# Attention with a mixture of experts on one core: the output projection in three passes of halves, and the tail's exponentials made once

**Profiler page.** How to read it: one execution, slowest core, us unless ns; L and a number is a source line. 1 busy time by engine, 2 the same in 40 slices (tenths; PEclk the granted TensorE clock), 3 DMA queues, 4 the chain that set the end, 5 groups by cost and what they waited for, 6 DMA issues and landing times.

```text
span 1346.7 us, 41783 instructions
## 1 busy us (share of the span) xinstructions
PE 1310.6 (97%) x17363; PEld 860.3 (64%) x17363; DVE 1190.6 (88%) x2143; ACT 1204.7 (89%) x1918; POOL 1156.1 (86%) x1189
## 2 busy tenths in 40 slices
PE   6999999999999999999999999999999999999997
PEld 3777656666666666666666666666666666666665
DVE  6698898988999898989898898989898999989885
ACT  6877789989999999998999999998999899989987
POOL 4889889888989799988989798979988898979867
PEclk9999999999999999999999999999999999999999
DMA  5101112120203021211202030202121120203101
GB/s 190 47 12 44 28 35 52 26 60 18 69 12 74 3 54 33 49 37 27 60 21 64 16 72 10 70 7 51 36 48 37 26 62 18 68 13 71 33 2 33
DMA packets 38876, 56.82 MB, mean 42 GB/s; under 512 B 9184, under 2 KB 20864, under 8 KB 38016
## 3 DMA queue, kind: packets, MB, share of 16 engines
q1 hardware_dynamic: 38688, 54.16, 16.1%
HBM read 11.01 MB, written 1.05 MB: 9 GB/s over the span
## 4 chain that ended last, share of the span: by engine, by line
PE 66%; ACT 12%; DVE 9%; POOL 6%; issue 4%; DMA 1%; SPq 1%; POOLq 0%; ACTq 0%; DVEq 0%
PE ps_s L677 12%; PE ps_s L678 12%; PE ps_a L489 11%; PE ps_o L705 6%; PE ps_o L704 6%; PE ps_o L702 6%; ACT ph L878 5%; DVE max_p L1035 3%; POOL pl L1335 3%; ACT ps_s L889 3%; ACT pf L886 2%; PE ps_a L512 2%; DVE pl L1179 2%; DVE turn L1046 2%; PE ps_h L464 1%
## 5 line engine op out<-in xcount | busy, mean ns | idle before, releaser
L1335 POOL TENSOR_TENSOR pl<-pf,ph 128x512 f16<-128x512 f32 x640 | 731.9, 1163 | 105.9 <-ACT pf L886 102.6
L1035 DVE TENSOR_REDUCE max_p<-ps_a 128x1 f32<-128x512 f32 x1016 | 684.2, 683 | 85.2 <-PE ps_a L489 72.6
L878 ACT ACTIVATE ph<-ps_s 128x1024 f16<-128x1024 f32 x512 | 530.0, 1035 | 74.8 <-PE ps_s L678 68.1
L702 PE MATMUL ps_o<-v,ph 128*128 128x65 f16 x4096 | 447.1, 192 | 3.1 <-POOL pl L1335 2.2
L704 PE MATMUL ps_o<-v,ph 128*128 128x64 f16 x4096 | 447.6, 193 | 0.0
L705 PE MATMUL ps_o<-v,pl 128*128 128x65 f16 x4096 | 446.3, 192 | 0.0
L702 PEld LDWEIGHTS ps_o<-v,ph 128*128 128x128 f16 x4096 | 380.6, 97 | 69.1 <-POOL pl L1335 3.2
L704 PEld LDWEIGHTS ps_o<-v,ph 128*128 128x128 f16 x4096 | 376.6, 97 | 69.0 <-issue 0.3
L677 PE MATMUL ps_s<-qm,km 128*128 128x512 f16 x1024 | 387.8, 379 | 11.2 <-DVE pl L1179 9.8
L678 PE MATMUL ps_s<-qm,km 66*128 66x512 f16 x1024 | 389.8, 381 | 0.0
L489 PE MATMUL ps_a<-km,qm 128*128 128x512 f16 x1016 | 385.6, 380 | 0.2 <-DVE max_p L1035 0.2
(11 more groups left out here) (198 smaller groups left out, 1388.2 us busy)
## 6 DMA issues: line engine op xcount, KB each, us to landing
swapped<-turn SPq DMA_DIRECT2D x256, 64.0 KB, 2.1
km<-qk_hi SPq DMA_DIRECT2D x32, 128.0 KB, 2.3
qm<-qk_hi SPq DMA_DIRECT2D x32, 128.0 KB, 2.4
qm<-qk_lo SPq DMA_DIRECT2D x32, 128.0 KB, 2.4
km<-qk_hi SPq DMA_DIRECT2D x64, 64.0 KB, 2.0
qm<-qk_hi SPq DMA_DIRECT2D x16, 256.0 KB, 3.5
km<-qk_lo SPq DMA_DIRECT2D x16, 256.0 KB, 4.1
w_sb<-w SPq DMA_DIRECT2D x2, 1024.0 KB, 8.5
```

Source lines behind the costliest of these rows:

```text
L702: mm(dst[:, 0:OW], ph[:, L % 4, c], v_sb[a][:, kt, 0:OW], start=(kt == 0 and qt == 0), stop=False, skip_group_check=True)
L878: nc.scalar.activation(ph[:, L % 4, :].rearrange("p (i q) -> p i q", i=2), ps_s[:, L % 2, :, :], ACT.Exp, scale=SCALE)\
L1035: V.tensor_reduce(max_p[:, U % 2, qt, kc:kc + 1], src, AX.X, ALU.max).then_inc(aux_free, 1)
L1335: G.tensor_tensor(pl[:, L % 4, c], pf[:, n % PF, :], ph[:, L % 4, c], ALU.subtract).then_inc(pl_pool, 1)
```

**Starting point.**

- median of 3 runs: 1347.66 us
- the profiled execution: its time, its span: 1348.5 us, 1346.7 us
- TensorE, VectorE, ScalarE, GpSimd busy: 97%, 88%, 89%, 86%
- granted TensorE clock, mean: 0.996
- L512, the output projection, on TensorE: 256 records, 32 projections: 36.3 us
- L507, the transpositions ahead of it: 128 records, 32 times 4: 20.2 us, 0.63 us for 4
- L1035, maxima on VectorE: 1016: 683 ns each
- L1179, low halves on VectorE: 384: 682 ns each
- L1335, low halves on GpSimd: 640: 1163 ns each
- L878, wide exponential on ScalarE: 512: 1035 ns each
- L886 and L889, exponentials of 512 columns: 640 and 384: 610 and 622 ns each

**Computes.**

```python
xn = layernorm(x)
q, k, v = split(xn @ w_qkv.T)                     # to 16 heads of 64
q = q * cos + rotate_half(q) * sin + fenc         # the same for k
attn = softmax((q @ k.T) * 64 ** -0.5)            # 2048 x 2048 for each head
s = concat_heads(attn @ v) @ w_out.T + b_out      # 1024 -> 128
g = silu(ffn(xn))                                 # 64 routed experts (top 8) and 2 shared ones
return x + s * g
```

**Modification.** For the pairs before the last, the output projection is turned round: the weights of the pair, split into a high and a low half by GpSimd (`split_out`, once a pair), are the stationary operand, and the turned output of 512 tokens, split into halves by ScalarE (`ot_hi`) and VectorE (`ot_lo`), is the moving one. Three products of 512 columns (high by high, low by high, high by low) give the sum with the output's dimension on partitions, and `s_acc` is kept that way. In the last pair the sums of each chunk are transposed once (`turn_s`, units 1 to 4), scaled, and given the bias; gate and input follow in units 2, 3 and 6 (`OUT_AT`), and the last pair's own projection stays as it was (`turn_last`, `out_last`), with its two closing steps now for all four chunks. The input is loaded again in unit 1 in place of unit 4.

In the last 13 steps (`tail`) no wide exponential is made. ScalarE makes the first tile's in place in float32, from which VectorE takes both halves (a copy, then the subtraction), and the second tile's in float16 and float32; every tail step is `shared`, so GpSimd has one tile of it.

```diff
+TAIL = PAIR_STEPS - 2 * STEPS + MAX_AT + LEAD - 1
+
+
+def tail(L, g):
+
+    return g == PAIRS - 1 and L >= TAIL
+
+
+def shared(L, g):
 
     step = L % (NQ * STEPS)
-    return step < 16 or step % 2 == 0
-
-
-def dve_tiles(L):
-
-    return sum(shared(i) for i in range(L))
-
-
-def pool_tiles(L):
-    return 2 * L - dve_tiles(L)
-
-
-PAIR_DVE = dve_tiles(PAIR_STEPS)
-PAIR_POOL = pool_tiles(PAIR_STEPS)
+    return step < 16 or step % 2 == 0 or tail(L, g)
...
-        out.append(("turn_o", (U - 1) % NQ))
+        out.append(("turn_last" if last else "turn_o", (U - 1) % NQ))
+    if last and 1 <= U <= NQ and s == 4:
+        out.append(("turn_s", U - 1))
     if U > NQ and s == 6:
-        out.append(("out_proj", (U - 1) % NQ))
+        out.append(("out_last" if last else "out_proj", (U - 1) % NQ))
...
+OUT_AT = {(2, 3): [(0, 0)], (3, 1): [(1, 0)], (3, 3): [(0, 1)], (3, 5): [(1, 1)], (3, 7): [(0, 2)], (6, 1): [(1, 2)]}
...
+                elif kind == "turn_s":
+                    pe.wait_ge(aux_free, on_dve(SUMMED[k]))
+                    for i in range(QT):
+                        last = nc.tensor.transpose(dst[:, i * P:(i + 1) * P], s_acc[:, QT * it[1] + i, :], eye_sb[:])
+                elif kind == "out_proj":
+                    pe.wait_ge(aux_free, on_dve(turned))
+                    pe.wait_ge(wo_split, g + 1)
+                    last = mm3(dst, wo_hi[:], wo_lo[:], ot_hi[:], ot_lo[:])
+                elif kind in ("turn_o", "turn_last"):
...
-                nc.scalar.activation(ph[:, L % 4, :].rearrange("p (i q) -> p i q", i=2), ps_s[:, L % 2, :, :], ACT.Exp, scale=SCALE)\
-                    .then_inc(exp_high, 1)
+                if tail(L, g):
+                    nc.scalar.activation(ps_s[:, L % 2, 0, :], ps_s[:, L % 2, 0, :], ACT.Exp, scale=SCALE).then_inc(exp_dve, 1)
+                    nc.scalar.activation(ph[:, L % 4, QC:], ps_s[:, L % 2, 1, :], ACT.Exp, scale=SCALE).then_inc(exp_high, 1)
+                else:
+                    nc.scalar.activation(ph[:, L % 4, :].rearrange("p (i q) -> p i q", i=2), ps_s[:, L % 2, :, :], ACT.Exp, scale=SCALE)\
+                        .then_inc(exp_high, 1)
...
+                if shared(L, g) and not tail(L, g):
                     act.wait_ge(exp_high, L + 1 + PAIR_STEPS * g)
...
+            def high_turned(k):
+
+                act.wait_ge(aux_ready, k + 1)
+                nc.scalar.activation(ot_hi[:], aux_bank(k), ACT.Copy).then_inc(ot_high, 1)
...
+                elif kind == "turn_o":
+                    dve.wait_ge(ot_high, HIGHS[k + 1])
+                    V.tensor_tensor(ot_lo[:], src, ot_hi[:].bitcast(F32), ALU.subtract).then_inc(aux_free, 1)
                 elif kind == "out_proj":
+                    sums = s_acc[:, QT * it[1]:QT * it[1] + QT, :].rearrange("p t d -> p (t d)")
+                    if g == 0:
+                        V.tensor_copy(sums, src).then_inc(aux_free, 1)
+                    else:
+                        V.tensor_tensor(sums, src, sums, ALU.add).then_inc(aux_free, 1)
+                elif kind == "turn_s":
                     t = slice(QT * it[1], QT * it[1] + QT)
-                    src = src.rearrange("p (t d) -> p t d", t=QT)
-                    if g == PAIRS - 1 and it[1] >= NQ - 2:
-                        last_pair(it[1], k)
-                    elif g == 0:
-                        V.tensor_copy(s_acc[:, t, :], src).then_inc(aux_free, 1)
-                    else:
-                        V.tensor_tensor(s_acc[:, t, :], src, s_acc[:, t, :], ALU.add).then_inc(aux_free, 1)
+                    V.scalar_tensor_tensor(out=s_acc[:, t, :], in0=src.rearrange("p (t d) -> p t d", t=QT), scalar=wmax[:, 2:3],
+                                           in1=bout_sb[:].unsqueeze(1).to_broadcast([P, QT, D]),
+                                           op0=ALU.mult, op1=ALU.add).then_inc(aux_free, 1)
+                elif kind == "out_last":
+                    last_pair(it[1], k)
...
+                    if tail(L, g):
+                        V.tensor_copy(ph[:, L % 4, 0:QC], ps_s[:, L % 2, 0, :]).then_inc(ph_dve, 1)
+                        dve.wait_ge(ph_dve, L - TAIL + 1)
                     V.tensor_tensor(pl[:, L % 4, 0:QC], ps_s[:, L % 2, 0, :], ph[:, L % 4, 0:QC], ALU.subtract).then_inc(pl_dve, 1)
...
-                    if last and NQ < U < UNITS - 1 and s == STEPS - 1:
-                        finish(U - 1 - NQ, k)
-                    if last and U == UNITS - 1 and s == 2:
-                        dve.wait_ge(aux_free, on_dve(k))
-                        bias_out(NQ - 2)
-                        gate_out(NQ - 2)
-                    if last and U == UNITS - 1 and s == 3:
-                        bias_out(NQ - 1)
+                    if last and (U, s) in OUT_AT:
+                        for part, c in OUT_AT[U, s]:
+                            dve.wait_ge(aux_free, on_dve(k))
+                            (gate_out, add_out)[part](c)
...
+            def split_out(g):
+                pool.wait_ge(wo_loaded, DMA * (g + 1))
+                G.tensor_copy(wo_hi[:], wo_sb[:]).then_inc(wo_high, 1)
+                pool.wait_ge(wo_high, g + 1)
+                G.tensor_tensor(wo_lo[:], wo_sb[:], wo_hi[:].bitcast(F32), ALU.subtract).then_inc(wo_split, 1)
...
+                    if U == 2 and s == 6 and not last:
+                        split_out(g)
```

More of the change, by code:

```diff
@@ L56, with dve_tiles, pool_tiles @@
 SPLIT_AT = 27
-def shared(L):
+TAIL = PAIR_STEPS - 2 * STEPS + MAX_AT + LEAD - 1
+def tail(L, g):
+    return g == PAIRS - 1 and L >= TAIL
+def shared(L, g):
     step = L % (NQ * STEPS)
-    return step < 16 or step % 2 == 0
-def dve_tiles(L):
-    return sum(shared(i) for i in range(L))
-def pool_tiles(L):
-    return 2 * L - dve_tiles(L)
-PAIR_DVE = dve_tiles(PAIR_STEPS)
-PAIR_POOL = pool_tiles(PAIR_STEPS)
+    return step < 16 or step % 2 == 0 or tail(L, g)
+def dve_tiles(L, g):
+    return sum(shared(i, g) for i in range(L))
+def pool_tiles(L, g):
+    return 2 * L - dve_tiles(L, g)
+PAIR_DVE = dve_tiles(PAIR_STEPS, 0)
+PAIR_POOL = pool_tiles(PAIR_STEPS, 0)
 assert PAIR_POOL % PF == 0
@@ L93, in items @@
     if U > NQ and s == 4:
-        out.append(("turn_o", (U - 1) % NQ))
+        out.append(("turn_last" if last else "turn_o", (U - 1) % NQ))
+    if last and 1 <= U <= NQ and s == 4:
+        out.append(("turn_s", U - 1))
     if U > NQ and s == 6:
-        out.append(("out_proj", (U - 1) % NQ))
+        out.append(("out_last" if last else "out_proj", (U - 1) % NQ))
     return out
-THIRD = {"v": 2, "turn_max": 5, "proj": 3, "turn_o": 3, "out_proj": 4}
+THIRD = {"v": 2, "turn_max": 5, "proj": 3, "turn_o": 3, "out_proj": 4, "turn_s": 3, "turn_last": 3, "out_last": 4}
 def head_items():
@@ L157, in order @@
                 out += items(U, s, g == PAIRS - 1)
-    return out + [("turn_o", NQ - 1), ("out_proj", NQ - 1)]
+    return out + [("turn_last", NQ - 1), ("out_last", NQ - 1)]
 ORDER = order()
-TURNED = [0]
+TURNED, HIGHS, SUMMED = [0], [0], [0]
 for _item in ORDER:
-    TURNED.append(TURNED[-1] + (_item[0] == "turn_o"))
+    TURNED.append(TURNED[-1] + (_item[0] == "turn_last"))
+    HIGHS.append(HIGHS[-1] + (_item[0] == "turn_o"))
+    SUMMED.append(len(SUMMED) if _item[0] == "out_proj" else SUMMED[-1])
 def item_bank(k):
@@ L286, in program @@
         wo_sb = sb("wo_sb", [P, D], F32)
+        wo_hi = sb("wo_hi", [P, D], F32R)
+        wo_lo = sb("wo_lo", [P, D], F32R)
+        ot_hi = sb("ot_hi", [P, QC], F32R)
+        ot_lo = sb("ot_lo", [P, QC], F32R)
         o_raw = sb("o_raw", [P, 2, QT, OW], F32)
@@ L325, in program @@
         w_loaded, w_scaled, w_high, w_split = sem("w_loaded"), sem("w_scaled"), sem("w_high"), sem("w_split")
-        wo_loaded = sem("wo_loaded")
+        wo_loaded, wo_high, wo_split, ot_high = sem("wo_loaded"), sem("wo_high"), sem("wo_split"), sem("ot_high")
         aux_ready, aux_free, ot_copied = sem("aux_ready"), sem("aux_free"), sem("ot_copied")
@@ L335, in program @@
         exp_high, exp_dve, exp_pool = sem("exp_high"), sem("exp_dve"), sem("exp_pool")
+        ph_dve = sem("ph_dve")
         pl_dve, pl_pool = sem("pl_dve"), sem("pl_pool")
@@ L414, in unit @@
                     sp.wait_ge(aux_ready, k)
+                    if g > 0:
+                        sp.wait_ge(wo_split, g)
                     sp.dma_start(wo_sb[:], w_out[g]).then_inc(wo_loaded, DMA)
@@ L449, in _ @@
             for U in range(1, UNITS):
-                if U == NQ:
+                if U == 1:
                     sp.dma_start(x_again[:], x[0].rearrange("(t p) d -> p t d", p=P)).then_inc(ld_again, DMA)
@@ L478, in aux @@
                     pe.wait_ge(aux_free, on_dve(BEFORE[k]))
-                    if ORDER[BEFORE[k] - 1][0] == "turn_o":
+                    if ORDER[BEFORE[k] - 1][0] == "turn_last":
                         pe.wait_ge(ot_copied, TURNED[BEFORE[k]])
@@ L503, in aux @@
                         last = mm3(dst[:, i * DH:(i + 1) * DH], xh16[:, t], xl16[:, t], w_hi[:, P:], w_lo[:, P:])
```

(77 more changed lines are left out.)

**Effect.** Run time went up by 0.83%.

| | before | after |
|---|---|---|
| median | 1347.56 us (1345.62 to 1349.08, 4 runs) | 1359.17 us (1356.86 to 1361.15, 4 runs) |
| ratio, 95% interval | | 1.0083 (1.0071 to 1.0096) |
| profiled execution: span | 1346.7 us | 1356.1 us |
| TensorE, VectorE, ScalarE, GpSimd busy | 97%, 88%, 89%, 86% | 97%, 89%, 89%, 85% |

A forecast was written before the change was run, and what follows sets the result against it. TensorE, 97% busy, was taken to bound the kernel almost everywhere. Savings of 3.5 us in the projections, less 1.5 for transpositions, plus 3 and 1.5 in the tail, made 6.5 us less: about 1341 us, range 1336 to 1346.

The forecast's parts named there:

- The step that failed: Units with a pair's first and last chunk: VectorE's new 0.69 us operation and wait lose about half of TensorE's 6 us.
- The rival that came true: VectorE waits for ScalarE's copy, maxima free banks late, TensorE stalls 0.4 us more than saved in 28 units: 1353 us; slower 0.07.
- TensorE's own gain: Output projections before the last pair: 0.97 us becomes about 0.75, 0.22 us less, 28 times, 6 us.
- Last pair, units 1 to 4: Four new transpositions of the sums on TensorE, at most 0.63 us each, pipelined nearer 0.35: 1.5 us more.
- Tail: After the last maxima: 3 us saved by the changed exponentials, 1 to 2 us by closing steps leaving the last unit.
- the exponentials' part: Tail: three exponentials of 512 columns bring ScalarE from 1.86 to about 1.5 us a step; 12 steps save 3 us.
- the forecast step: Tail: TensorE, needing about 1.6 us a step, sets the pace in place of ScalarE's 1.86; 0.25 us saved each.
- The closing steps that left the last unit: Last unit: VectorE's bias, gate and input steps, which held back a low half, leave it: 1 to 2 us less.

**Why the prediction was wrong.**

The forecast was 1341 us, in a range of 1336 to 1346; the measured time is 1359.17 us, 11.6 above before.

Units are counted from 0 in each pair of heads: a unit is 512 queries of one head, a pair has eight, and an output projection lies in units 5, 6 and 7 and in the first unit of the next pair, called unit 8 here. In seven pairs that makes 28 units.

**Main cause.** In each of these 28 units VectorE, which works in a fixed order, stands idle for a high half that ScalarE makes only behind three exponentials (1.20 us each, 33.6 us in all), and then does 0.6 us of new work; what stands behind both comes late (the next low half by 1.4 us in unit 5), and TensorE waits for it: 0.74 us in unit 5 and 0.50 in unit 8 for a low half, 0.39 in unit 6 for a shared bank. The seven pairs take 12.0 us longer in units 5 to 8. With ScalarE's copy moved ahead of two of the exponentials, and everything else as in the change, the kernel took 1342.29 us: 17 us less than the change and 0.46% below before. With VectorE's wait alone removed (and the subtraction replaced by a copy at least as long in the mean) it took 1345.45 us, with the subtraction alone removed 1345.11, with both removed 1342.50.

**The step that failed** is the one that priced VectorE: the new operation was counted at 0.69 us, the wait for ScalarE's copy was named but not given a length, and both together were said only to use up the 0.2 us that TensorE gains, in two of four units. They cost that gain and 1.7 us more a pair, and in all four units: unit 5 became 0.72 us longer than before, unit 6 0.39, unit 7 0.10 and unit 8 0.50. In unit 6 VectorE had been busy only 16.32 of 18.78 us. The length of the wait was there to be read in the trace of before:

```profile
862.78 0.62 ACT L899 ACTIVATE ot_sb<-ps_a 128x512 f32<-128x512 f32 x1
```

ScalarE copied the turned output from 862.78 to 863.40. The subtraction's place in VectorE's order is between a maximum that had started at 861.46 and one that started at 862.72. Bound to that copy it could not start before 863.4, about 1.3 us after VectorE was free.

**The rival that came true** was the one given as the strongest way to the slower side: the maxima and low halves late behind ScalarE's copy and the subtraction, at 0.4 us a unit more than is saved, 1353 us. Measured it is 12.0 / 28 = 0.43 us a unit in the mean, spread over 0.10 to 0.72. The mechanism and its size were right; the chance of 0.07 for the slower side left it too little. Its total was also added up too low: 28 times 0.4 is 11.2, and with the forecast's own 1.5 for the last pair and 4.5 for the tail that gives about 1356 us; the rest up to 1359 is the last pair and the tail, below. What it missed is that wait and work hurt together far more than apart. Against the kernel with neither, both cost 2.4 us a pair and the wait alone 0.5. The stand-in copy alone cost 0.6, and that came where the copy was longer than the subtraction; the subtraction with its wait cut from 1.20 to 0.36 us cost less than 0.1.

**TensorE's own gain** was right: one projection fell from 0.97 us to 0.78, 0.19 against 0.22 forecast, and that is 0.7 us a pair when VectorE doesn't stand in the way, 5 us in all.

**Last pair, units 1 to 4:** forecast 1.5 us for four transpositions, measured 3.2. The transpositions' part was well sized: without VectorE's gate and input steps units 2 to 4 were still 1.25 us longer than before, 0.4 us for each chunk. Left out of the sum were the gate and input steps themselves, moved into units 2 and 3, where VectorE also has maxima to reduce: without them units 2 to 4 were 1.4 us shorter.

**Tail:** forecast 3 us from the exponentials and 1 to 2 from the closing steps that leave the last unit, 4.5 in all; measured 3.9 in the last two units. The sum was near, but the exponentials' part was not: with the old exponentials put back those units took 31.15 us in place of 30.13, so they give 1.0 us and not 3. In the last unit the forecast step is right: 13.59 us became 11.79, 0.22 us for each of 8 steps, and TensorE, busy 11.53 of 11.79 us, sets the pace. In the unit before it the same change costs 0.8 us (17.56 to 18.34): there VectorE still had maxima, the new form gives it a tile in every step and a copy with it (busy 14.77 us in place of 7.76), and TensorE waited 1.33 us in place of 0.30 for maxima. The closing steps that left the last unit gave 1.5 us there (15.10 to 13.59), as forecast. The last 1.35 us of the 3.9 are in unit 6, where the granted clock in the profiled run of before was 0.91 and TensorE was busy 1.5 us longer for the same instructions; they are probably not the change's, so that the sum of 3.9 is near 4.5 in part by luck. ScalarE was also not alone in setting the pace before: with the wide exponential back and VectorE free of closing steps, a step of the last unit took 1.7 us (13.59 / 8) and not 1.86.

**What to carry to other kernels.**

When an operation is moved to an engine with a fixed order, look up in the trace when its operand is made, not only how long it runs: here an idle 1.2 us ahead of a 0.6 us operation, neither of which cost much alone, turned a gain of 5 us into a loss of 12. A copy that only a late consumer needed can stand at the end of its engine's step; once a busy engine takes it next, it has to be moved forward, and that one move of an instruction was worth 17 us.

**What the runs showed of the hardware that was not expected.**

- A copy of 704 columns of float32 between two SBUF tiles, into float32r, took VectorE from 506 to 1490 ns for the same instruction (median 754), while the subtraction that reads PSUM and one SBUF tile took 691 to 692 ns in all of its 28 places. The Trainium skill, in "GPSIMD Engine Reference", section "Specifications", says that GpSimd's SBUF interfaces are shared with VectorE, with contention for VectorE instructions in a two-port mode or with two SBUF inputs; the spread agrees with it, though no run here took GpSimd away or shows the copy's mode. In the trace the copy at 292.92 took 0.52 us, and GpSimd's instruction ended at 292.94; the one at 274.48 took 1.44 us, over an instruction of GpSimd that ran from 274.27 to 275.53.
- The step that adds the input again has two SBUF inputs and shows the same kind of spread in the trace of before: 1.53 us for one shape at 1331.56, while GpSimd worked, and 0.69 us at 1340.94, after GpSimd's last low half had ended at 1337.89.
- But for the kernel with that copy, nearly all units repeat within 0.02 us from pair to pair and from run to run, while the start varies by 4 us (189.2 to 193.0), so a difference of 0.1 us a unit can be read from one trace where the total can't show it.
